# Second attention: the order of a score pair and of a half of the row sums on TensorE

## The diff under test

The second score pair that TensorE computes within a step (pair j = 2 of the next batch) goes behind unit 0 instead of behind unit 2. The second half of the row sums of the batch before goes behind unit 2 instead of behind unit 0. VectorE's, ScalarE's and GpSimd's programs stay as they are.

```diff
-SCORES_AFTER, WEIGH_AFTER = {2: (2,), 3: (3,), 7: (4,), 9: (5, 6), 11: (7,)}, 5
+SCORES_AFTER, WEIGH_AFTER = {0: (2,), 3: (3,), 7: (4,), 9: (5, 6), 11: (7,)}, 5
+SUMS_AFTER = 2
 ...
                 transposed_scores(n, u)
-                if u == 0 and n:
+                if u == SUMS_AFTER and n:
                     add_up(n - 1, 1)
```

## The program it belongs to

```python
def _L1_xattn_ref(query, key_value, Wq, bq, Wk, bk, Wv, bv, Wo, bo):
    ...
    scores = jnp.einsum('bhqd,bhkd->bhqk', Q, K) / scale
    weights = jax.nn.softmax(scores, axis=-1)
    attn = jnp.einsum('bhqk,bhkd->bhqd', weights, V)
    attn = attn.transpose(0, 2, 1, 3).reshape(B, SQ, H * Dh)
    return attn @ Wo.T + bo
```

## The kernel as it stood

| what | before |
|---|---|
| median of 3 runs | 727.15 us (725.01 to 732.38) |
| span of the profiled execution | 726.4 us |
| TensorE busy | 685.5 us, 94% |
| VectorE busy | 550.9 us, 76% |
| ScalarE busy | 361.6 us, 50% |
| GpSimd busy | 340.6 us, 47% |
| mean granted TensorE clock | 0.993 |

### Profiler output for the unedited kernel

The page is one execution under the profiler, slowest core; times in us unless marked ns, Lnnn a source line. Parts: engine busy times, 40 slices in busy tenths (PEclk is TensorE's granted clock), DMA queues, the critical chain, the costliest instruction groups (busy, mean ns, idle before and its releaser), DMA issues.

```text
span 726.4 us, 16788 instructions
## 1 busy us (share of the span) xinstructions
PE 685.5 (94%) x6599; PEld 577.1 (79%) x6599; DVE 550.9 (76%) x1192; ACT 361.6 (50%) x699; POOL 340.6 (47%) x232
## 2 busy tenths in 40 slices
PE   8889999999999899999998999999997999999998
PEld 5778788875567899999886776777765887999998
DVE  5688888887867498964568888888888776858464
ACT  2212222226852666564776778778777453232323
POOL 2232433426972488884444787787787000000000
PEclk9999999999999999999999999999999999999999
DMA  9979100003983986671554797778640000000000
GB/s 291 343 227 80 43 26 26 27 25 91 219 195 84 194 266 185 182 235 21 116 136 95 160 184 172 164 171 168 145 104 2 3 1 14 1 26 0 26 14 27
DMA packets 66525, 81.59 MB, mean 112 GB/s; under 512 B 32802, under 2 KB 55938, under 8 KB 65138
## 3 DMA queue, kind: packets, MB, share of 16 engines
q1 hardware_dynamic: 63346, 72.68, 41.6%
q0 software_dynamic: 2816, 3.67, 3.1%
q10 hardware_dynamic: 288, 4.19, 1.4%
HBM read 60.45 MB, written 19.31 MB: 110 GB/s over the span
## 4 chain that ended last, share of the span: by engine, by line
PE 62%; DVE 12%; ACT 10%; DMA 6%; issue 6%; POOL 4%; SPq 0%; DVEq 0%; POOLq 0%; ACTq 0%
PE psum L1274 7%; PE psum L1291 6%; PE psum L2569 6%; PE psum L895 6%; ACT probs L1966 5%; PE psum L1732 5%; DMA kparts_d<-kp 4%; PE psum L360 4%; PE psum L2263 3%; PE psum L2250 3%; PE psum L2222 3%; PE psum L2288 2%; PE psum L931 2%; ACT qpk L1956 2%; PE psum L1740 2%
## 5 line engine op out<-in xcount | busy, mean ns | idle before, releaser
L2057 DVE TENSOR_REDUCE mx<-psum 112x2 f32<-112x750 f32 x128 | 113.2, 925 | 8.1 <-PE psum L2222 7.6
L1966 ACT ACTIVATE probs<-psum 125x448 f32<-125x448 f32 x192 | 91.1, 558 | 16.2 <-PE psum L2250 15.6
L895 PE MATMUL psum<-w_parts,c_parts 128*125 128x512 f32 x282 | 72.8, 409 | 4.2 <-DVE kv L651 4.0
L1873 POOL TENSOR_TENSOR half_sum<-probs 125x896 f32<-125x896 f32 x30 | 62.4, 2081 | 28.5 <-ACT probs L1966 28.5
L895 PEld LDWEIGHTS psum<-w_parts,c_parts 128*125 128x125 f32 x282 | 52.5, 189 | 19.1 <-DVE kv L651 3.7
L2250 PE MATMUL psum<-qpk,kpk 128*128 128x112 bf16 x768 | 60.4, 213 | 4.3 <-ACT probs L1966 4.2
L2222 PE MATMUL psum<-kpk,qpk 96*128 96x375 bf16 x256 | 62.2, 325 | 2.3 <-DVE mx L2057 2.2
L2250 PEld LDWEIGHTS psum<-qpk,kpk 128*128 128x128 bf16 x768 | 45.5, 98 | 23.3 <-issue 7.4
L1879 POOL TENSOR_TENSOR tile_sum<-half_sum,probs 125x896 f32<-125x896 f32 x30 | 62.9, 2098 | 2.3
L1574 ACT ACTIVATE ctx_all<-psum,cols 128x448 f32<-128x448 f32 (+1 forms) x40 | 22.4, 561 | 80.9 <-PE psum L1740 80.9
L1546 POOL TENSOR_TENSOR rs<-ve,mhalf 112x4 f32<-112x4 f32 (+1 forms) x5 | 4.4, 887 | 106.6 <-DVE ve L1589 106.6
(11 more groups left out here) (256 smaller groups left out, 1656.3 us busy)
## 6 DMA issues: line engine op xcount, KB each, us to landing
we<-in_we SPq DMA_DIRECT2D x6, 2048.0 KB, 8.6
kparts_d<-kp SPq DMA_DIRECT2D x16, 562.5 KB, 5.6
kpk<-kparts_d SPq DMA_DIRECT2D x32, 281.2 KB, 4.7
ctx_all<-in_ctxT SPq DMA_DIRECT2D x16, 375.0 KB, 4.0
kpk<-kparts_d SPq DMA_DIRECT2D x32, 187.5 KB, 5.2
we<-in_we ACTq DMA_DIRECT2D x2, 2048.0 KB, 12.9
kpk<-kparts_d SPq DMA_DIRECT2D x32, 93.8 KB, 4.2
qparts_d<-qp SPq DMA_DIRECT2D x16, 168.0 KB, 3.3
```

What stands on the lines that cost most here:

```text
L895: ins = pe.matmul(banks[B_KV[t]][0:KT, :], parts_of[:, x, k, t * KT:(t + 1) * KT], w_parts[:, k, w], start=(k == 0 and (x, w) == SPLIT[0]) ...
L1873: pool.tensor_tensor(half_sum[:, m], probs[:, m, 0], probs[:, m, 1], ALU.add)\
L1966: act.activation(probs[:, m, t, g * HU * SQ:(g + 1) * HU * SQ], banks[B_ST[u % 3]][0:KT, 0:HU * SQ], ACT.Exp, scale=SCALE)\
L2057: dve.tensor_reduce(mx[:, n % 2, MAX_AT + 2 * j:MAX_AT + 2 * j + 2], psum[0:SQ, first:first + 2, 0:SK], AX.X, ALU.max)\
```

## Timing with the edit

Slower: a run takes 0.79% more time than it did.

| | before | after |
|---|---|---|
| median of the timed runs | 730.49 us (20 runs) | 736.23 us (20 runs) |
| ratio to before, 95% interval | | 1.0079 (1.0057 to 1.0102) |
| span of the profiled execution | 726.4 us | 734.5 us |
| TensorE / VectorE / ScalarE busy | 685.5 / 550.9 / 361.6 us | 685.5 / 550.5 / 361.2 us |

The kernel is 5.7 us slower (736.23 - 730.49; the interval is 4.2 to 7.5 us), about half of the 11.5 us of the sum. The busy times moved by 0.4 us at most: only idle time was added. Beside the experiments four executions of the kernel before were in a slower state at a low granted clock (0.981 to 0.988); the ratios leave them out, so a ratio need not be the quotient of the two medians.

A forecast was written before the change was run, and what follows sets the result against it. The prediction took a closed loop of TensorE, ScalarE and VectorE, about 11 us per batch with little slack, as the bound. Fourteen batches at 0.82 us gave 11.5 us, so 727.15 + 11.5 = 738.6 us, range 731 to 742.

The forecast's parts named there:

- the 11.5 us of the sum: Predicted total rise over batches 1 to 14 of the second attention: 14 x 0.82 us, added to 727.15 us.
- The early score pair can't be used early, because its maximum stands behind the reciprocal.: VectorE: pair 2's maximum stays behind the previous batch's reciprocal, which already idles 0.40 us for the row sums; no gain.
- The delay finds no slack behind the reciprocal.: After maxima 2 and 3, score pair 5, the weighing and pair 6 move too, passing on the 0.92 us delay.
- the way to an unchanged time: Rival: the delay dies in VectorE idle time, such as 0.28 us before pair 6's maximum; 727 us; within 1% had 0.2.
- The sums start 0.92 us later, of which 0.82 us count.: Sums move from 479.82 to 480.74 us, behind unit 2; about 0.1 us per batch off for starts not touching exactly.
- Batches 1 to 14 pay alike.: Fourteen batches each lose 0.82 us; batch 0 has no earlier sums and batch 15 no next maxima.

## Review

### Why the time rose, and by half of what was predicted

The main cause of the measured outcome, 736.23 against 730.49 us, is that VectorE's reciprocal waits for the row sums and stands ahead of the maxima of score pairs 2 and 3. Moving the sums from behind unit 0 to behind unit 2 makes the reciprocal start later: its idle time grows from 0.40 to 1.12 us. The maxima behind it, the score pairs that reuse their banks, the multiplication, the weighing that waits for it, and the next batch's start all move with it. An ordinary step grows from 10.97 to 11.69 us. With TensorE's changed order kept and the reciprocal put behind maximum 2 on VectorE, a step took 10.85 us and the kernel 728.04 us, 0.9969 of before (0.9929 to 1.0009): the loss is gone, so it came through that one wait. Of the 14 steps that were expected to pay, only nine pay the full 0.72 us. That and the smaller cost per step (0.72 us, not 0.82) are why the kernel lost 5.7 us and not 11.5. (A score pair is the scores of two heads, of which VectorE takes the maxima; a unit is one of the twelve blocks of transposed scores in a step; the weighing multiplies the exponentials by the values.)

Point by point:

- *The early score pair can't be used early, because its maximum stands behind the reciprocal.* Right. With the change the pair is computed from 484.02 us, and its maximum starts at 486.97 us, right behind the reciprocal. With the maximum put ahead, it started 0.53 us after the pair. The Trainium skill's page "PSUM — Partial Sum Buffer", section "Engine vs sequencer instructions", says that the queues of ScalarE, VectorE and GpSimd are strictly first in, first out; these traces agree, in that the maximum stayed behind a reciprocal that idled 1.12 us.
- *The delay finds no slack behind the reciprocal.* Right. The reciprocal's extra idle time, 1.12 - 0.40 = 0.72 us, and the step's growth, 11.69 - 10.97 = 0.72 us, are the same. With the sums alone moved, the extra wait was 0.40 us and the step grew by 0.39. VectorE's idle time ahead of maximum 6, 0.28 us, stayed at 0.28 us: it waits for score pair 6, which moves along. So the way to an unchanged time, a delay that dies in such idle time, didn't happen in ordinary steps.
- *The sums start 0.92 us later, of which 0.82 us count.* Too much: 0.72 us. I took the place behind unit 2 to stay where it was in time. Before, the sums ahead of unit 1 held TensorE for 0.52 us, start to start (490.79 to 491.31 us in one step); now the score pair stands there and holds it for 0.33 us (484.02 to 484.35). So the place behind unit 2 itself comes 0.2 us earlier: 1.02 us after unit 0 (483.82 to 484.84), against 1.23 before (479.51 to 480.74). The stretches ahead of the block and behind it changed as well, by 0.11 us less and 0.09 us more, and nearly cancel. I had read the two durations, 0.59 and 0.49 us, as the time that the queue is held; their difference is 0.10 us, that of the start-to-start times is 0.19. From unit 0 to the sums it was 0.31 us and became 1.02, 0.71 more. The Trainium skill's page "Perfetto Trace Analysis", section "Tensor Engine Instruction (MATMUL, LD_WEIGHTS)", says that TensorE's end times are estimated by the profiler and not observed; the rows agree, since the next matmul starts 0.16 us ahead of the score pair's printed end.
- *Batches 1 to 14 pay alike.* Wrong, and the larger miss: of the 4.7 us by which the sum was too high, 3.3 us come from the steps that pay less or nothing, and 1.4 us from 0.82 in place of 0.72 us per step. Nine steps pay 0.72 us each, 6.5 us. Step 11 has 1.2 us of statistics on VectorE ahead of the reciprocal, and the sums have arrived when they end: 11.65 and 11.66 us. In steps 13 and 14 ScalarE splits weights behind unit 2 and TensorE waits about a microsecond for it; they got 0.12 and 0.19 us shorter. The last step, which has no next batch, was taken at nothing and got 0.41 us shorter. Steps 1 and 4 were already longer before, 11.33 and 11.46 us (in step 1 the sums waited for GpSimd), and grew by 0.36 and 0.23 us. With the new order in steps up to 10 only, steps 1 to 14 still took 6.30 of the 6.74 us more: of the last four, step 12 alone had paid 0.72 us, and the other three had given 0.3 us back. I had looked at one step only, and the mean distance of the reciprocals, 11.6 us against 10.98 us in that step, already said that some steps are unlike it.

The sum by what was measured: 9 x 0.72 + 0.36 + 0.23 + 0.01 - 0.12 - 0.19 = 6.8 us in steps 1 to 14 of the profiled executions, 6.4 us with the last step's 0.41 us taken off, beside 5.7 us (4.2 to 7.5) in the medians. The predicted direction and the range held; the central value, 11.5 us more, was twice the measured rise. That 736.23 us lies only 2.4 us from the 738.6 us forecast is in part luck: the forecast stood on three executions with a median of 727.15 us, and twenty gave 730.49 us, 3.3 us more. By the ratio, 1.0079, the outcome was the one within 1%, to which I had given 0.2, while slower by over 1% had 0.77; the interval, 1.0057 to 1.0102, just reaches past 1%.

A second cost exists but is not in the change. With the score pair alone moved behind unit 0, and the sums left there, a step took 11.27 us: both blocks stand ahead of unit 1, and ScalarE idles 0.39 us between its first two exponentials. That this wait is what lengthened the step is read from the trace and was not tried. The change avoids it by taking the sums away from that place.

### What to carry to other kernels

When work is reordered on one engine, follow each moved result to its reader's own queue: an early result is worth nothing behind an instruction that waits, and a late one can delay everything that stands behind its reader. Move the two orders together: here the same order of TensorE cost 0.72 us per step with the reciprocal first and gained 0.12 us with the maximum first. Before multiplying by the number of steps, list each step's length once; those that deviate can have another limit. Here, of five, two paid in part and three paid nothing.

### What the runs showed of the hardware that was not expected

Step 4 had a gap in the middle of the sixteen matmuls of the sums. The timeline before, of that place (PEld is TensorE's weight load, "issue" a wait for nothing that the profile shows):

```profile
435.44 1.11 PE L2276 MATMUL psum<-tile_sum,halves 125*32 125x112 f32 x16
...
436.16 0.15 PEld L2276 LDWEIGHTS psum<-tile_sum,halves 125*32 125x32 f32 x5 [0.39 <-issue]
```

It recurred ahead of the same weight load, the twelfth of the sums, in the kernel with the score pair alone moved, with 0.65 us of TensorE idle time and a step of 12.28 us. In the kernel with the changed order and the reciprocal behind maximum 2 it came ahead of the second weight load of the sums, and step 4 took 11.38 us where its neighbours took 10.85:

```profile
437.74 0.11 PEld L2277 LDWEIGHTS psum<-tile_sum,halves 125*32 125x32 f32 x1
...
438.28 0.35 PEld L2277 LDWEIGHTS psum<-tile_sum,halves 125*32 125x32 f32 x15 [0.43 <-issue]
```

Counted from the step's start, all three places are the same one: fifteen weight loads stand ahead of the gap (4 + 11, 4 + 11, and 4 + 2 + 8 + 1). That points to the place in TensorE's program and not to the operation. It doesn't come each time: the changed kernel has the same program of TensorE as the kernel with the reciprocal behind maximum 2, shows no gap there, and its step 4 was as long as its neighbours. What the engine waits for was not tried and stays open.

Outside steps 1 to 14, six profiled executions took between 567.1 us (730.1 - 162.98) and 572.3 us (733.4 - 161.12), though these kernels differ there only in the order within steps 0 and 15, which is worth 0.41 us. So a total of one execution can't show the differences of this case, while the ordinary steps repeat to 0.03 us. Part of the spread goes with the granted clock: of the twenty executions of the changed kernel the two with a mean clock of 1.000 took 731.84 and 734.50 us, the two with 0.984 took 741.37 and 742.59 us.
